# Normalised rows of slots 6 to 18 transposed by DMA after the split, in place of TensorE

**Trace summary.** One profiled execution on the slowest core, in us unless ns is written; L12 is line 12 of the kernel. 1 busy time (PEld: TensorE's weight loads), 2 busy tenths in 40 slices (PEclk: granted clock), 3 DMA queues, 4 the chain that ended last, 5 costly groups with the idle time before them and its releaser, 6 DMA issues. The chain is left out here.

```text
span 332.0 us, 5644 instructions
## 1 busy us (share of the span) xinstructions
PE 304.8 (92%) x1509; PEld 152.2 (46%) x1509; DVE 245.9 (74%) x565; ACT 214.8 (65%) x303; POOL 231.3 (70%) x298
## 2 busy tenths in 40 slices
PE   1997996999999999969979999999999999999982
PEld 1644643555455555534424444444444444444441
DVE  5788966666775665843778889888898898976971
ACT  3577777767766854422787777977769877777620
POOL 2355655037777778931877799999988998999752
PEclk9999999999999999998999999999999999999998
DMA  6899589004999368550042244542453533444222
GB/s 214 326 315 389 181 318 379 6 0 93 249 246 237 65 109 209 107 100 18 0 80 54 44 111 96 82 111 73 87 113 64 113 79 81 111 97 79 70 61 95
DMA packets 75599, 43.64 MB, mean 131 GB/s; under 512 B 66032, under 2 KB 66032, under 8 KB 75440
## 3 DMA queue, kind: packets, MB, share of 16 engines
q1 hardware_dynamic: 72768, 34.09, 42.4%
q0 software_dynamic: 2800, 9.18, 7.8%
HBM read 22.81 MB, written 4.19 MB: 81 GB/s over the span
## 5 line engine op out<-in xcount | busy, mean ns | idle before, releaser
L1008 PE MATMUL psum<-WT,STAGE 128*128 128x512 bf16 x512 | 121.5, 383 | 4.5 <-DMA STAGE<-STAGE 2.6
L530 POOL TENSOR_TENSOR STAGE<-STAGE 128x512 f32<-128x512 f32 x64 | 81.3, 1270 | 25.9 <-DVE STAGE L1414 25.5
L1008 PEld LDWEIGHTS psum<-WT,STAGE 128*128 128x128 bf16 x512 | 50.2, 98 | 66.2 <-issue 4.4
L1026 PE MATMUL psum<-WT,CT 128*128 128x512 bf16 x256 | 64.6, 379 | 2.3 <-DMA CT<-STAGE 2.3
L1414 DVE SCALAR_TENSOR_TENSOR STAGE<-psum,sx,STAGE 128x512 f32<-128x512 f32 x64 | 47.8, 748 | 18.4 <-PE psum L1008 9.5
L727 ACT ACTIVATE STAGE<-psum,sx 128x512 f32<-128x512 f32 x64 | 43.2, 675 | 19.6 <-PE psum L1008 19.4
L915 PE MATMUL psum<-CT,hT 128*128 x228 | 52.5, 380 | 1.0 <-issue 1.0
L915 PE MATMUL psum<-CT,xT 128*128 x228 | 52.4, 379 | 0.8 <-DVE CT L1209 0.4
L746 ACT ACTIVATE STAGE<-STAGE,sh 128x2048 int16<-128x2048 f32 x15 | 30.0, 2003 | 25.2 <-DVE sh L1478 25.2
L1026 PEld LDWEIGHTS psum<-WT,CT 128*128 128x128 bf16 x256 | 24.9, 98 | 32.9 <-DMA CT<-STAGE 3.5
L1421 DVE TENSOR_REDUCE sh<-STAGE 128x1 f32<-128x1024 f32 x31 | 37.4, 1206 | 0.0
(11 more groups left out here) (164 smaller groups left out, 413.4 us busy)
## 6 DMA issues: line engine op xcount, KB each, us to landing
STAGE<-experts_dram SPq DMA_DIRECT2D x4, 1024.0 KB, 9.6
STAGE<-w_gate_dram SPq DMA_DIRECT2D x8, 512.0 KB, 8.9
STAGE<-w_up_dram SPq DMA_DIRECT2D x8, 512.0 KB, 8.9
STAGE<-w_down_dram SPq DMA_DIRECT2D x8, 512.0 KB, 5.1
STAGE<-ln_weight_dram SPq DMA_DIRECT2D x1, 1024.0 KB, 5.4
X<-x_dram,idx POOLq DMA_INDIRECT x16, 6.0
STAGE<-STAGE SPq DMA_TRANSPOSE x16, 2.4
out_dram<-CT,idx POOLq DMA_INDIRECT x16, 2.8
```

The costliest lines, as they stand in the source:

```text
L530: nc.gpsimd.tensor_tensor(hw[par][:, c * D:(c + 1) * D], h[:, c * D:(c + 1) * D], lnw[:, c * D:(c + 1) * D], ALU.mult).then_inc(hw_ok, 1)
L1008: done_by = nc.tensor.matmul(ps[pair(n)].rearrange("p (c i) -> p c i", i=P), qxT[par][:, k, :], block_w[:, k, :, :], start=(k == 0), stop= ...
L1026: done_by = nc.tensor.matmul(d_ps[par].rearrange("p (c i) -> p c i", i=P), qT[par][:, k, :], rows_w[:, k, :, :], start=(k == 0), stop=(k = ...
```

**Timings so far.**

- median of 3 runs: 333.87 us (333.65 to 335.31)
- profiled execution: 333.69 us, its span 332.0 us
- TensorE matmul busy: 304.8 us (92%)
- VectorE / ScalarE / GpSimd busy: 245.9 us (74%) / 214.8 us (65%) / 231.3 us (70%)
- mean granted TensorE clock: 0.992 of full speed
- transposes by DMA of the weights: 12, each 128x2048 bf16
- hardware DMA queue: 34.09 MB, 42.4% of 16 engines' span

**Reference program.**

```python
def experts(hidden, token_ids, W):           # Wg = Wu = Wd = ctx
    expert_ids = jnp.minimum(jnp.clip(token_ids, 0, 24999) // 6250, 3)
    for e in range(4):
        g = jax.nn.silu(jnp.einsum('bsd,fd->bsf', hidden, W[e]))
        u = jnp.einsum('bsd,fd->bsf', hidden, W[e])
        y = jnp.einsum('bsf,df->bsd', g * u, W[e])
        out = jnp.where((expert_ids == e)[..., None], y, out)

def ffn(x, w_gate, w_up, w_down, ln_weight): # 512 -> 2048 -> 512
    h = jax.nn.silu(bit_linear(x, w_gate)) * bit_linear(x, w_up)
    h = rms_norm(h, ln_weight)
    return bit_linear(h, w_down)             # rows to 8 bits, weights to -1, 0, 1

x = x + experts(_layernorm(x), ids, ctx)
x = x + ffn(_layernorm(x), w_gate, w_up, w_down, ln_weight)
```

**Modification.** From slot 6 on, `xn` is split in SBUF into `xs` (high half by ScalarE, low half by VectorE), and one DMA transpose of 128x1024 float16 puts both halves into `xT`. Its issue stands in SyncE's queue in block t for slot t + 2, ahead of the weight transpose of that block. TensorE has no `slot_xt` for these slots, and `slot_z` waits for the DMA. Slots 0 to 5 stay as they were. The output of the magnitude sums, which nothing reads, moves into a free part of `WT`, and `xs` takes its space.

```diff
-        w_junk = sb("w_junk", [P, WCH], BF16)
+        xs = [sb(f"xs{i}", [P, 2 * D], F16) for i in range(2)]
...
+        w_junk = down_f[:, 2 * NX * D:2 * NX * D + WCH // 2].bitcast(BF16)
...
+        BY_DMA = 6
...
+        def nth(s):
+
+            return 16 * ((s - BY_DMA) // 2 + 1)
...
-            for c in range(3 * WN):
-                weights_T(c)
-                if c < WN:
-                    load(sp, 2 * (c + 2 * WN))
-                    load(sp, 2 * (c + 2 * WN) + 1)
...
+            def slot_xT(s):
+                sp.wait_ge(xl_ok, s + 1)
+                sp.wait_ge(z_ok, s - 1)
+                sp.dma_start_transpose(out=xT[s % 2][:, :, :], in_=xs[s % 2][:, :]).then_inc(xT_in[s % 2], 16)
+
+            for t in range(4, NS):
+                if t + 2 < NS:
+                    slot_xT(t + 2)
+                for c in QUANT.get(t, []):
+                    weights_T(c)
+                    if c < WN:
+                        load(sp, 2 * (c + 2 * WN))
+                        load(sp, 2 * (c + 2 * WN) + 1)
...
             def slot_xh(s):
+                if s >= BY_DMA:
+                    act.wait_ge(xn_ok, s + 1)
+                    if s >= BY_DMA + 2:
+
+                        act.wait_ge(xT_in[s % 2], nth(s - 2))
+                    nc.scalar.activation(xs[s % 2][:, 0:D], xn[s % 2][:, :], ACT.Copy).then_inc(xh_ok, 1)
+                    return
...
             def slot_z(s):
                 off = pe.value_load(off_i[0:1, s:s + 1], min_val=0, max_val=(E - 1) * CE)
-                pe.wait_ge(xh_ok, s + 1)
+                if s >= BY_DMA:
+                    pe.wait_ge(xT_in[s % 2], nth(s))
+                else:
+                    pe.wait_ge(xh_ok, s + 1)
...
                 slot_ht(t - 1)
                 slot_z(t)
-                if t + 2 < NS:
-                    slot_xt(t + 2)
...
             def slot_xl(s):
 
                 dve.wait_ge(xh_ok, s + 1)
+                if s >= BY_DMA:
+                    nc.vector.tensor_tensor(xs[s % 2][:, D:], xn[s % 2][:, :], xs[s % 2][:, 0:D],
+                                            ALU.subtract).then_inc(xl_ok, 1)
+                    return
```

More of the change, by code:

```diff
@@ L237, in routed_experts_then_quantised_ffn @@
         xt_ok = sem("xt_ok")
+        xT_in = [sem(f"xT_in{i}") for i in range(2)]
         z_ok = sem("z_ok")
@@ L410, in _ @@
                 load(sp, piece)
-            for c in range(3 * WN):
-                weights_T(c)
-                if c < WN:
-                    load(sp, 2 * (c + 2 * WN))
-                    load(sp, 2 * (c + 2 * WN) + 1)
-                if c == 2 * WN - 1:
-                    sp.dma_start(lnw, ln_weight.partition_broadcast(P)).then_inc(lnw_in, 16)
+            def slot_xT(s):
[10 more added lines that the diff above has]
+                        load(sp, 2 * (c + 2 * WN) + 1)
+                    if c == 2 * WN - 1:
+                        sp.dma_start(lnw, ln_weight.partition_broadcast(P)).then_inc(lnw_in, 16)
             tile_qxT(0, 0)
@@ L652, in slot_xn @@
                 if s >= 2:
-                    act.wait_ge(xt_ok, s - 1)
+                    if s - 2 >= BY_DMA:
+                        act.wait_ge(xl_ok, s - 1)
+                    else:
+                        act.wait_ge(xt_ok, s - 1)
                 nc.scalar.activation(xn[s % 2][:, :], x_rows(s), ACT.Identity, bias=col(nmr, s % 4),
@@ L761, in weight_abs @@
                         act.wait_ge(w_abs, c)
-                    nc.scalar.activation(w_junk[:, :], w_chunk(c), ACT.Abs, accum_out=col(wsum, c)).then_inc(w_abs, 1)
+                    nc.scalar.activation(w_junk, w_chunk(c), ACT.Abs, accum_out=col(wsum, c)).then_inc(w_abs, 1)
             weight_abs(2)
@@ L938, in slot_z @@
                 product(z_ps[s % 2], xT[s % 2], off, 0, 1)
-                pe.wait_ge(xl_ok, s + 1)
+                if s < BY_DMA:
+                    pe.wait_ge(xl_ok, s + 1)
                 product(z_ps[s % 2], xT[s % 2], off, 1, 0).then_inc(z_ok, 1)
```

**After the run.** Slower: a run takes 2.1% more time than it did.

The kernel after took 344.59 us (median of 4 runs, 340.38 to 345.92), the kernel before 334.59 us (4 runs, 333.65 to 335.39): 10.0 us more by the medians. The ratio is 1.0209, 95% interval 1.0151 to 1.0267; it compares only executions within 1.5% of the fastest of their kernel, so two of the four at 345.7 and 345.9 us, of which the profiled one (345.67 us, span 343.9) is one, are not in it. By the ratio the loss is 0.0209 x 334.59 = 7.0 us. The four times follow the mean granted clock of TensorE: 340.38 us at 0.988 of full speed, 343.50 at 0.979, 345.67 at 0.968 and 345.92 at 0.967.

The account below looks back on a forecast made before the run. TensorE was taken to set the pace of the expert-stage slots, with the DMA engines full from about 80 to 105 us. Terms -5.7 + 5.6 + 1.5 + 1 = +2.4 us gave 336.3 us, range 330 to 341.

Parts of the forecast that it names:

- TensorE's gain from the transposes that it no longer does: Expert-stage slots: dropping four transposes of normalised rows saves TensorE 0.44 us per slot, 5.7 us over 13 slots.
- The time that the DMA engines spend on a transfer: DMA engines: each new 128x1024 transpose costs about 1.7 us by busy share, nearer 1.1 us by landing times.
- the engines as full from 80 to 105 us: DMA engines while slots also load 1 MB of down weights: share 0.99 at 248 GB/s, no room for four more transposes.
- the size of TensorE's waiting: Expert stage: TensorE's waits for rows sent by DMA, put at 5.6 + 1.5 + 1 us.
- The 5.6: Full DMA stretch, about 80 to 105 us: TensorE waits for four transposes, 4 x (1.1 to 1.7) = 4.4 to 6.8 us.
- the 1.5: Same full stretch: 1 to 2 us more for latency, a transpose landing 3 us or so after issue.
- only 1 us for all later slots: Remaining slots: new transpose stands behind a weight transpose, little slack in a 5.6 us slot, a further 1 us lost.
- on engines that have room: Expert-stage slots: ScalarE and VectorE copies stay, read from SBUF instead of PSUM, with room; no cost counted.
- the forecast's other side: Expert stage: better overlap and two slots' slack keep 4 to 5 us gain, 329.5 us; 0.25 for faster by over 0.5%.
- each of the four transfers is issued behind a weight transpose and its loads: In-order DMA queue, about 80 to 105 us: this position makes TensorE wait for the last of them, 4.4 to 6.8 us.

**Why the prediction was right or wrong.**

The main cause of the measured outcome is that TensorE now waits for rows that come late by DMA, mostly because 1 MB loads of weights are issued right ahead of them in the same queue. With the subtraction of the split read from PSUM, so that VectorE is not held up, the kernel took 344.57 us with the 13 transfers and 327.69 us without them: 16.9 us for waiting. With the bytes of the loads cut to a sixteenth or less it took 331.91 us, so 12.7 of the 16.9 go with the loads. With all the bytes, but the loads one block later in the queue, the kernel after took 337.82 us in place of 344.59. The same 13 transfers beside the kernel before, to a tile that nobody reads, left it at 334.86 us: the traffic alone has no cost that shows, the wait has.

Point by point:

- The direction was right, the size was not: 336.3 us (330 to 341) was forecast, 344.59 was measured, 10.0 us of loss by the medians (7.0 by the ratio) in place of about 2.
- TensorE's gain from the transposes that it no longer does, forecast as 13 x 0.44 = 5.7 us, was right. A slot without a wait takes 5.62 us in place of 6.05, and the kernel without the transposes, the transfers and the hold-up of VectorE gains 7.1 us, with an interval of 5.1 to 9.8. In the result none of it is left.
- The time that the DMA engines spend on a transfer was about right. The forecast had 1.1 to 1.7 us for each; the queue's share gives 1.76. It had the engines as full from 80 to 105 us; after the change the share is about 1 until 115.
- The step that failed is the size of TensorE's waiting, forecast as 5.6 + 1.5 + 1 = 8.1 us, where the transfers cost 16.9. The 5.6 were the engines' time for four transfers, and the 1.5 went with a landing some 3 us after issue. The runs showed three things in its place. First, rows issued right behind a load are not 3 us away: the five for which TensorE waited in the kernel after reached it 6.15 to 6.47 us after their issue, and the median landing was 4.4 us. With the loads one block later in the queue the engines were as full (share 1.07 from 80 to 115 us), yet the transfers landed a median 3.2 and at most 4.2 us after issue, and the kernel took 6.8 us less. So the engines' time for four transfers was not the measure of the cost. From slot 8's products to slot 12's TensorE took 104.69 - 78.77 = 25.9 us before and 110.30 - 77.38 = 32.9 after; the difference of 7.0 happens to be four times 1.76, but with the loads later these slots took 28.2 us with the same transfers. Second, the fall of the clock was not in the sum. Behind three waits of 2.1 to 4.3 us, groups of products that take 2.75 us took 4.14, 4.43 and 5.30, 5.6 us more in the profiled execution. With products that nobody reads put into the waits the kernel took 340.87 to 341.71 us, in place of 340.38 to 345.92. Third, the load of the last weight vector was not in the sum, only 1 us for all later slots. The rows issued right behind it came 6.3 us after their issue, and TensorE waited 4.33 us for them, the longest wait of all. From slot 12's products to slot 18's it took 153.02 - 110.30 = 42.7 us after and 140.71 - 104.69 = 36.0 before, a loss of 6.7 us where the forecast, with 1 us of waiting against the 0.44 us saved per slot, had a gain.
- That the copies of the split move to SBUF "on engines that have room" was wrong for VectorE. With both operands in SBUF its subtraction took 2.34 us in place of 0.68 when GpSimd was rounding weights, seven times out of 13 with the transfers left out, twice in the kernel after. With the transfers left out but this subtraction kept, the kernel took 334.41 us, no gain at all. With one operand in PSUM it took 327.69. It did not decide the result, since with the transfers in place the same edit changed nothing (344.57 against 344.59): the waits for the transfers cover it. But it means that the forecast's other side, 4 to 5 us of gain left if the transfers were hidden, was not to be had in this form.
- That each of the four transfers is issued behind a weight transpose and its loads was right, and it costs more than the forecast gave it.

What stays open: the 4.2 us that the transfers still cost with the short loads. The trace of that kernel shows four waits of 0.8 to 1.5 us. Each is for rows that were issued 3.9 to 5.3 us after their subtraction had ended, behind a weight transpose and a short load, and that came 3.2 to 3.6 us after their issue. That points at the late issue and not at the transfer's own duration, but no run put the transfer ahead of the weight transpose. How the 12.7 us divide between the loads' bytes and their place was measured only with the subtraction from SBUF.

**What to carry to other kernels.**

Before work moves from a full engine to DMA, look at the stretch and not at the average: here the hardware queue took 42% of the DMA engines over the whole span and all of them just where the consumer had two slots of slack. Then look at what is issued right ahead of a transfer that an engine waits for: moving the loads by one block in the same queue gave back 6.8 us with the same bytes, and the same transfers for nobody cost nothing that shows. A late transfer costs its wait and can cost the low clock of TensorE behind it. When an operand moves from PSUM to SBUF on VectorE, check what GpSimd does at that moment, because the instruction can take three times as long.

**What the runs showed of the hardware.**

- A VectorE subtraction of 128x512 with both inputs in SBUF took 2.34 us beside a GpSimd instruction of 1.89 us that had begun 0.09 us earlier, and 0.68 us with one input in PSUM. Where the subtraction had begun first, at 101.82 us in the trace without transfers, it took 0.80 us and the GpSimd instruction 2.20.
- A DMA transpose of 128x1024 two-byte elements took 1.76 us of the 16 DMA engines and landed 3.1 to 6.3 us after issue. With the engines as full, but the loads one block later in the queue, it landed 3.1 to 4.2 us after issue.
- Issuing one weight transpose took SyncE 1.3 to 3.2 us in the kernel after, 4.82 us behind the loads moved one block later, and up to 6.16 us in the kernel before with the transfers beside it.
- TensorE's granted clock fell behind idle stretches of 3.34, 2.08 and 4.33 us in the kernel after, and not behind those of 0.74 and 1.62. The length of the stretch alone does not decide: eight products took 3.47 us behind 2.61 us of idle time in the kernel before, and 1.89 us behind 2.80 us in the kernel with the unread products.
